# First attention's softmax with per-head exponentials, key copies on all partitions, and loads placed elsewhere in the queue

### Which function is being tuned?

```python
def layer0(x, cond):
    # attention: 16 heads of 32, scores scaled by min(cond, 4)
    scores = einsum('bhqd,bhkd->bhqk', q * beta, k) / sqrt(32)
    attn = softmax(where(causal, scores, min))
    y = (attn @ v) @ Wo.T
    # gated FFN; its three matrices are 16-entry table lookups, 1376 inner rows
    return x + (silu(y @ lut[gate].T) * (y @ lut[up].T)) @ lut[down].T

def layer1(x1):
    h = x1 @ W.T + adapter(x1)          # one low-rank adapter per sequence
    idx = top 8 of each sequence's 64 tokens by h @ w_router, sorted
                                        # 256 chosen rows in all
    sel = h[idx]
    # RMS norm, q/k/v with biases, rope, causal attention of 16 heads of 128 over the
    # chosen rows, output projection, RMS norm, gated FFN of 2048, sigmoid gate
    return x1 + h with the chosen rows replaced
```

### What does the change do?

The maximum is made negative by the reduction and is no longer subtracted by VectorE: it is the bias of the exponential, which ScalarE now runs once per head (64 columns) in place of once per half turn (1024 columns). Keys go to `kbd` by two activations on all 128 partitions with a 0/1 scale per partition, where eight copies of 32 partitions stood; the clearing of `kbd` falls away, and half of `probT` is cleared by VectorE. The order inside ScalarE's and VectorE's turns is new, and the table units are dealt out anew (69 in the eight turns, 67 before). The first half of `x1` is loaded in three pieces, partly ahead of the last stores of y, and the wait for it moves from ahead of an FFN step to the addition that reads it; the splits of y move to later steps. Half of `wq` is loaded in four pieces among the stores of the last four linear tiles, where it was one load after all of them. In the second attention the first exponentials and the first division move ahead by one item, and two waits of TensorE are split.

```diff
-        UNITS_TURN = [6, 10, 9, 10, 9, 10, 9, 4]
-        UNITS_BLOCK = [[3, 3], [5, 5, 5, 4], [4, 4, 4, 4, 3], [4, 4, 4, 4, 3], [5, 5, 5, 4], [5, 5, 5, 4],
+        UNITS_TURN = [8, 8, 10, 9, 10, 9, 10, 7]
+        UNITS_BLOCK = [[2], [4, 4, 4, 4, 3], [4, 3, 5, 4, 3], [4, 3, 4, 4, 4], [5, 5, 4, 5], [5, 4, 5, 5],
                        [4, 4, 4, 4, 3], [4, 4, 4, 4, 3]]
...
+        SPLIT_Y = {1: 1, 4: 2, 7: 3}
...
+            def load_x1(k0, k1):
+                sp.dma_start(x1[:, k0:k1, 0:TOK // 2], xT[:, k0:k1, 0:TOK // 2]).then_inc(x1_in[0], 16)
...
+            sp.wait_ge(s_done, NCA)
+            load_x1(3, 4)
             store_y(NCA - 2)
+            load_idx(2 * GROUPS[1][0] + 3)
             store_y(NCA - 1)
+            load_x1(0, 2)
+            sp.wait_ge(y_stored, 16 * NCA)
+            load_x1(2, 3)
             load_y(NCF - 1)
-            sp.dma_start(x1[:, :, 0:TOK // 2], xT[:, :, 0:TOK // 2]).then_inc(x1_in[0], 16)
-            load_idx(2 * GROUPS[1][0] + 3)
             sp.wait_ge(d_done, 2)
...
+            def store_tiles(c, t):
+                n = NT * c + t
+                sp.wait_ge(h_copied, n + 1)
+                sp.dma_start(tile_rows(h_dram, n), h_tile[:, t % 2, :]).then_inc(h_stored[t % 2], 16)
+                sp.wait_ge(out_added, n + 1)
+                sp.dma_start(tile_rows(out, n), out_tile[:, t % 2, :]).then_inc(out_stored[t % 2], 16)
+
+            with sp.Fori(0, NCF - 1) as c:
                 for t in range(NT):
-                    n = NT * c + t
-                    sp.wait_ge(h_copied, n + 1)
-                    sp.dma_start(tile_rows(h_dram, n), h_tile[:, t % 2, :]).then_inc(h_stored[t % 2], 16)
-                    sp.wait_ge(out_added, n + 1)
-                    sp.dma_start(tile_rows(out, n), out_tile[:, t % 2, :]).then_inc(out_stored[t % 2], 16)
+                    store_tiles(c, t)
+
+            def load_wq(k, n):
+                cols = slice(n * NHQ * HD // 2, (n + 1) * NHQ * HD // 2)
+                sp.dma_start(wq_sb[:, k, cols], wq[:, k, cols]).then_inc(qkv_in, 16)
 
             sp.wait_ge(h_done, NT * (NCF - 1))
-            sp.dma_start(wq_sb[:, 0:2, :], wq[:, 0:2, :]).then_inc(qkv_in, 16)
+            load_wq(0, 0)
+            load_wq(1, 0)
+            store_tiles(NCF - 1, 0)
+            load_wq(0, 1)
+            store_tiles(NCF - 1, 1)
+            load_wq(1, 1)
+            store_tiles(NCF - 1, 2)
+            store_tiles(NCF - 1, 3)
             sp.wait_ge(h_done, NPAIR)
...
-            nc.gpsimd.memset(kbd[:, :, :, :], 0.0).then_inc(zeroed, 1)
-            pool.wait_ge(w_lo, NPARTS)
-            nc.gpsimd.memset(probT[:, :, :, :], 0.0).then_inc(zeroed, 1)
+            nc.gpsimd.memset(probT[:, 1, :, :], 0.0).then_inc(zeroed, 1)
             nc.gpsimd.memset(onesr[:, :], 1.0).then_inc(zeroed, 1)
...
-            pe.wait_ge(rt_copied, 12)
-            pe.wait_ge(qkv_read, 16)
+            pe.wait_ge(qkv_read, 15)
 
             NG2 = NHQ // HG
             for g in range(NG2):
+                if g == 0:
+                    pe.wait_ge(rt_copied, 9)
+                elif g == 1:
+                    pe.wait_ge(rt_copied, 12)
                 if g + 2 < NG2:
                     scores2(g + 2)
...
-                for e in (2 * bank, 2 * bank + 1):
-                    for h in range(4):
-                        src = PS[32 * h:32 * h + 32, k_bank(c) + bank, (e % 2) * CA:(e % 2 + 1) * CA].rearrange("p (b t) -> p b t", b=BC)
-                        ins = nc.scalar.copy(kbd[32 * h:32 * h + 32, e, :, (h % 2) * S:(h % 2 + 1) * S], src)
+                src = PS[:, k_bank(c) + bank, :].rearrange("p (e b t) -> p e b t", e=2, b=BC)
+                for j in range(2):
+                    ins = nc.scalar.activation(kbd[:, 2 * bank:2 * bank + 2, :, j * S:(j + 1) * S], src, ACT.Copy,
+                                               scale=head_sb[:, j:j + 1])
...
-            def exps(c):
-                for t in range(NP_):
-                    act.wait_ge(shifted, 2 * c + t + 1)
-                    pr = prob[:, t, :, :].rearrange("p a b -> p (a b)")
-                    nc.scalar.activation(pr, pr, ACT.Exp).then_inc(exped, 1)
+            def exps(c, t):
+                act.wait_ge(soft, SOFT * c + 3 + t)
+                for h in range(NH0):
+                    ins = nc.scalar.activation(prob[:, t, h, :], prob[:, t, h, :], ACT.Exp, bias=negmax[:, t, h:h + 1])
+                ins.then_inc(exped, 1)
...
-                copy_keys(i + 1, 0)
+                    copy_keys(i + 1, 0)
+                if i in begun_in_turn:
+                    convert(2 * begun_in_turn[i] + 1)
+                exps(i, 0)
                 if i:
                     copy_keys(i + 1, 1)
-                if i in begun_in_turn:
-                    convert(2 * begun_in_turn[i] + 1)
-                exps(i)
+                exps(i, 1)
                 if i == 0:
+                    copy_keys(i + 1, 0)
                     copy_keys(i + 1, 1)
...
-                    if 1 <= n < NCF:
-                        split_y(n)
+                    if n in SPLIT_Y:
+                        split_y(SPLIT_Y[n])
...
-            for r in range(len(ROPED)):
-                if r == 4:
-                    copy_selected(1)
-                copy_turned(r)
-                if r == 4:
-                    root_selected(1)
-
             def exps2(g):
...
+            for r in range(len(ROPED)):
+                if r == 4:
+                    copy_selected(1)
+                if r == 11:
+                    exps2(0)
+                copy_turned(r)
+                if r == 4:
+                    root_selected(1)
...
+            nc.vector.memset(probT[:, 0, :, :], 0.0).then_inc(zeroed_low, 1)
...
-            def subtract_max(i):
-                b0 = SOFT * i
+            def find_max(i):
                 for t in range(NP_):
-                    dve.wait_ge(soft, b0 + 1 + t)
-                    nc.vector.tensor_reduce(rowmax[:, t, :], prob[:, t, :, :], AX, ALU.max).then_inc(soft, 1)
-                for t in range(NP_):
-                    dve.wait_ge(soft, b0 + 3 + t)
-                    nc.vector.tensor_tensor(prob[:, t, :, :], prob[:, t, :, :],
-                                            rowmax[:, t, :].unsqueeze(2).to_broadcast([P, NH0, S]),
-                                            ALU.subtract).then_inc(shifted, 1)
-
-            def sums(i):
-                b0 = SOFT * i + 4
-                for t in range(NP_):
-                    dve.wait_ge(exped, 2 * i + t + 1)
-                    nc.vector.tensor_reduce(rowsum[:, t, :], prob[:, t, :, :], AX, ALU.add).then_inc(soft, 1)
-                for t in range(NP_):
-                    dve.wait_ge(soft, b0 + 1 + t)
-                    nc.vector.reciprocal(rowinv[:, t, :], rowsum[:, t, :]).then_inc(soft, 1)
-
-            def normalise(i):
-                for t in range(NP_):
-                    dve.wait_ge(soft, SOFT * i + 7 + t)
-                    nc.vector.tensor_tensor(prob[:, t, :, :], prob[:, t, :, :],
-                                            rowinv[:, t, :].unsqueeze(2).to_broadcast([P, NH0, S]),
-                                            ALU.mult).then_inc(p_normed, 1)
+                    dve.wait_ge(soft, SOFT * i + 1 + t)
+                    nc.vector.tensor_reduce(negmax[:, t, :], prob[:, t, :, :], AX, ALU.max, negate=True).then_inc(soft, 1)
+
+            def normalise(i, t):
+                dve.wait_ge(exped, 2 * i + t + 1)
+                nc.vector.tensor_reduce(rowsum[:, t, :], prob[:, t, :, :], AX, ALU.add).then_inc(soft, 1)
+                dve.wait_ge(soft, SOFT * i + 5 + 2 * t)
+                nc.vector.reciprocal(rowinv[:, t, :], rowsum[:, t, :]).then_inc(soft, 1)
+                dve.wait_ge(soft, SOFT * i + 6 + 2 * t)
+                nc.vector.tensor_tensor(prob[:, t, :, :], prob[:, t, :, :],
+                                        rowinv[:, t, :].unsqueeze(2).to_broadcast([P, NH0, S]),
+                                        ALU.mult).then_inc(p_normed, 1)
...
-                early = 4 if i and i in made_in_turn else 0
                 if i:
                     split_out(i - 1)
                 scale_and_mask(i)
-                subtract_max(i)
+                find_max(i)
                 if i == NCA - 1:
                     split_y(0)
-                lut_units(u, early)
-                u += early
-                sums(i)
-                normalise(i)
+                elif i:
+                    lut_units(u, 1)
+                    u += 1
+                normalise(i, 0)
+                if 0 < i < NCA - 1:
+                    lut_units(u, 2)
+                    u += 2
+                normalise(i, 1)
...
+                elif c < NCF // 2:
+                    dve.wait_ge(x1_in[0], 48)
+                else:
+                    dve.wait_ge(x1_in[1], 16)
...
-                    if n == GROUPS[0][1] - 1:
-                        dve.wait_ge(x1_in[0], 16)
```

(70 more changed lines are left out.)

### What did one profiled run look like?

One profiled execution on the slowest core, in us unless ns is written; L12 is line 12 of the kernel. 1 busy time (PEld: TensorE's weight loads), 2 busy tenths in 40 slices (PEclk: granted clock), 3 DMA queues, 4 the chain that ended last, 5 costly groups with the idle time before them and its releaser, 6 DMA issues.

```text
span 926.2 us, 13521 instructions
## 1 busy us (share of the span) xinstructions
PE 866.7 (94%) x5384; PEld 723.9 (78%) x5384; DVE 687.6 (74%) x849; ACT 356.2 (38%) x676; POOL 12.9 (1%) x15
## 2 busy tenths in 40 slices
PE   7899999999889899999999999999995999896997
PEld 6798999989777688877878888888784445785996
DVE  5889898999769888898998883444453676776664
ACT  6475766756442212122121212222222012774552
POOL 1100000000000000000000000000000000000000
PEclk9899999999899999999999999999998899997999
DMA  7101111213243101010010101006435424621000
GB/s 265 40 25 64 54 34 41 64 41 100 100 158 126 34 0 35 1 34 17 17 35 10 43 0 58 1 0 261 171 125 209 163 117 161 247 92 45 1 0 23
DMA packets 25553, 69.78 MB, mean 75 GB/s; under 512 B 2976, under 2 KB 11552, under 8 KB 23328
## 3 DMA queue, kind: packets, MB, share of 16 engines
q1 hardware_dynamic: 25024, 67.52, 20.1%
q0 software_dynamic: 480, 1.57, 0.6%
HBM read 55.98 MB, written 13.11 MB: 75 GB/s over the span
## 4 chain that ended last, share of the span: by engine, by line
PE 73%; DVE 16%; issue 3%; ACT 3%; DMA 3%; POOL 0%; SPq 0%; DVEq 0%; ACTq 0%
PE PS L798 22%; PE PS L849 10%; PE PS L983 6%; PE PS L1085 5%; PE PS L642 4%; PE PS L704 4%; PE PS L927 4%; PE PS L1097 2%; PE PS L1026 2%; DVE spare L1452 2%; PE PS L657 1%; PE PS L718 1%; PE PS L727 1%; PE PS L744 1%; PE PS L755 1%
## 5 line engine op out<-in xcount | busy, mean ns | idle before, releaser
L798 PE MATMUL PS<-ys,wtabA 128*128 (+1 forms) x576 | 141.2, 402 | 12.9 <-DVE hf L1675 9.9
L798 PEld LDWEIGHTS PS<-ys,wtabA 128*128 128x128 f32 x576 | 111.8, 195 | 38.2 <-issue 13.0
L1260 ACT ACTIVATE sg<-PS 128x512 f32<-128x512 f32 x42 | 25.1, 599 | 193.0 <-PE PS L798 193.0
L798 PE MATMUL PS<-ys,wtabB 128*128 (+1 forms) x384 | 89.7, 389 | 0.0
L642 PE MATMUL PS<-xs,w_sb 128*128 128x256 f32 x672 | 84.9, 289 | 3.5 <-issue 3.5
L642 PEld LDWEIGHTS PS<-xs,w_sb 128*128 128x128 f32 x672 | 83.4, 197 | 4.8 <-issue 4.8
L798 PEld LDWEIGHTS PS<-ys,wtabB 128*128 128x128 f32 x384 | 72.1, 188 | 15.0
L1675 DVE TENSOR_TENSOR hf<-sg,PS 128x512 f32<-128x512 f32 x42 | 29.0, 690 | 51.9 <-ACT sg L1260 22.1
L849 PE MATMUL PS<-hs,wtabA 128*128 128x512 f32 x272 | 66.6, 389 | 0.0
L849 PEld LDWEIGHTS PS<-hs,wtabA 128*128 128x128 f32 x272 | 51.0, 188 | 10.8 <-issue 0.3
L1452 DVE TENSOR_SCALAR spare<-bit,lut_diff,lut_sb 128x1536 int32<-128x1536 int32 x55 | 58.8, 1087 | 0.0
(11 more groups left out here) (223 smaller groups left out, 1477.3 us busy)
## 6 DMA issues: line engine op xcount, KB each, us to landing
idx_raw<-in_idx SPq DMA_DIRECT2D x22, 384.0 KB, 3.3
y_dram<-yc SPq DMA_DIRECT2D x8, 512.0 KB, 3.6
y_raw<-y_dram SPq DMA_DIRECT2D x4, 1024.0 KB, 7.7
x<-in_xT SPq DMA_DIRECT2D x2, 2048.0 KB, 10.5
wq_sb<-in_wq SPq DMA_DIRECT2D x2, 2048.0 KB, 7.3
h_dram<-h_tile SPq DMA_DIRECT2D x16, 256.0 KB, 2.0
out_rows<-out_tile SPq DMA_DIRECT2D x16, 256.0 KB, 2.0
wo_sb<-in_wo SPq DMA_DIRECT2D x1, 4096.0 KB, 13.3
```

The lines of the kernel that those rows point to most:

```text
L798: mm = nc.tensor.matmul(PS[:, 4 + 2 * (f % 2) + q, :], w[a][:, q * D + k * P:q * D + (k + 1) * P], ys[b][:, k, bass.ds(c * CF, CF)], start ...
```

### How long did it take before?

| what | us |
| --- | --- |
| time, median of 3 runs (926.05 to 928.81) | 928.78 |
| the profiled execution: its own time / its span | 927.96 / 926.2 |
| TensorE busy | 866.7 (94%) |
| VectorE busy | 687.6 (74%) |
| ScalarE busy | 356.2 (38%) |
| mean granted TensorE clock, share of full | 0.972 |
| VectorE, in the turn from 86 us: both subtractions of the maximum | 2.35 |
| ScalarE, at 703.91 us: four activations of 128x128 with a scale | 1.15 |
| TensorE, 8 projection matmuls in the chain at 724.37 us (the second group) | 3.44 |
| TensorE, 24 FFN matmuls in the chain in steady state | 5.44 |
| TensorE, 24 FFN matmuls in the chain at 239.66 us (the first) | 8.45 |

### What was predicted before the run?

The prediction took TensorE to bound the kernel, busy 866.7 of 926.2 us. It summed 12 us (wq), 10 (FFN start) and 1 (second attention) to 23 us, giving 906 us, range 898 to 917.

### What happened to the run time?

Run time went down by 3.8%.

The kernel after takes 891.48 us, a median of 4 runs from 891.34 to 891.64; the kernel before took 927.41 us over the 4 runs now on record (924.95 to 928.81). The ratio is 0.9615, 95% interval 0.959 to 0.964: 36 us, 3.9%, faster.

The account below looks back on a forecast made before the run.

Parts of the forecast that it names:

- its four terms: Whole kernel: 12 us from loading wq, 10 at the FFN's start, 1 in the second attention, nothing separate for the start.
- wq loaded among the last linear tiles, 12 us: Projections of the chosen rows: the 10.1 us wait for wq and the slower eight matmuls behind it go, 12 us.
- That the biases would land in time: Projections of the chosen rows: with wq loaded earlier, the biases should land before the fifth tile needs them.
- x1, 5.4 us of wait and 2 of slow matmuls: FFN start: waiting later for x removes TensorE's longest hf wait, 5.4 us, and about 2 us of slower matmuls.
- The first y and the table units, 2.6 us: FFN start: y's split 2.3 us earlier takes most of a 3.0 us wait; fewer table units give perhaps 1 us.
- The start, which the forecast left out: Start of the kernel: no separate term; only plus or minus 2 us was counted for all turns.
- The second attention, 1 us: Second attention: the earlier first division gives about 1 us.
- The new softmax, plus or minus 2 us: All turns: some 2 us more ScalarE work a turn, interleaved with key copies; total effect plus or minus 2 us.
- The estimate of 0.23 us per exponential: ScalarE in each turn: 32 exponentials of 64 columns at 0.23 us need 7.3 us where two took 2.00.
- 2.4 us for the key copies: ScalarE in each turn: key copies shrink from 6.01 us to four activations, about 2.4 us.
- The rival, 4 us lost in each turn: Eight turns: serial exponentials delay transposes some 4 us each, 32 us against 23, ending near 938 us; slower's chance 0.04.

### Why the prediction missed

The forecast was 906 us, from 898 to 917; the kernel took 891.48. The direction was right, and 36 us came where 23 had been summed. The main cause of the outcome is that four stretches in which TensorE waited, and then ran at a lower clock, were taken away by moving work that is not the softmax. With four such parts alone on the kernel before, 29.8 of the 36 us are there (896.06 us). Taken out of the kernel after one at a time, the load of wq is worth 11.4 us, that of x1 7.7, the order of the second attention 6.2 and the place of a memset 2.4, 27.7 together. What is left comes from the turns' new order, key copies and table units, less what the per-head exponentials cost; that is by subtraction, as these three were not tried one by one.

By the two traces the gain is 4.5 us at the start, 15.3 in the FFN's first steps, 12.1 with wq and 4.9 in the second attention. The forecast had 0, 10, 12 and 1 for them, so three of its four terms were too small.

- wq loaded among the last linear tiles, 12 us: right. It measured 11.4 us put back alone; the wait of 10.1 us and the slow eight matmuls behind it (6.42 us against 3.59) went. That the biases would land in time was wrong: VectorE waits 1.57 us for them and TensorE 1.14.
- x1, 5.4 us of wait and 2 of slow matmuls: right, 7.7 us put back alone, and 8.0 us by the traces where it was added with the other three parts to the kernel before (from the scores of turn 7 to the FFN's ninth group 88.4 us, not 96.3).
- The first y and the table units, 2.6 us: mis-sized, and with the wrong cause. The new turns give 7.3 us there (81.1 us over the same stretch, not 88.4). The forecast held the missing subtraction to be what brings y forward. With the subtraction back alone, the wait for y is 1.1 us, where before it was 3.0. With the old turns and x1 early, it is 3.0, and VectorE's hf and hs cost another 8.7 us where they cost 4.8 after. So 1.1 of the 3.0 us are the subtraction's, and the rest, with hf and hs, comes from the other parts of the new turns. One of them is the number of table units: by the change's own lists the eight turns build 71 and not 69, against 67 before, which leaves the FFN's first steps 2 units of their first block where there were 6. Its share was not measured.
- The start, which the forecast left out: this is a step that failed, as it took the turns as one stretch worth plus or minus 2 us. 4.5 us arose before the second turn. A GpSimd memset of 3.51 us beside a VectorE table unit had made it 4.47 us long, not 1.07; the split of x came late, and TensorE waited 3.53 us and then ran slower. With the memset put back alone, the unit takes 4.46 us, the wait is back, and the kernel takes 893.88 us, 2.4 us more; 3.8 us by the trace until the FFN. The Trainium skill, "SBUF — State Buffer", in "SBUF: two separate sides", says that VectorE in some modes and GpSimd share a pair of ports that the instruction which starts first holds as a lock, while the other blocks. The trace agrees that one blocks: 4.46 less 1.07 is 3.39 us, nearly the memset's 3.51, and the small memset behind it waits in turn until the unit ends (0.96 us for 0.14). Which of the two starts first can't be read from the records: the unit's begins 0.14 us ahead of the memset's, but also 0.08 us ahead of the end of the VectorE instruction before it.
- The second attention, 1 us: mis-sized. Put back alone it costs 6.2 us. The forecast saw only the first division moved by one item. But ScalarE's first exponentials also moved ahead of the last copy, and with them TensorE starts 3.8 us earlier, and its clock over the next 25 us is 1.00 and not 0.86.
- The new softmax, plus or minus 2 us: a cost of 1.8 us by the traces, which is inside the forecast, and of 3.6 us in the times. With subtraction and whole exponentials put back alone the kernel takes 887.89 us, 3.6 us less. The estimate of 0.23 us per exponential was near (3.95 us for 16, 0.25 each), so was 2.4 us for the key copies (2 x 1.24), and the longer chain shows as 5.0 us of waits for probabilities against 3.2, and a 1.7 us wait for oT, in the first turn and the last. The rival, 4 us lost in each turn, did not come: between the scores of turns 1 and 7 the kernel after loses 0.1 us to the kernel before. The other 1.6 us of the 3.6 are a stretch of half clock behind a wait of TensorE at 392 us, which kernels that reach it 2 us earlier or 4 us later, with the same wait, don't have.

The general step that failed was the list of waits and their price. The forecast priced the waits for wq, x and the first y, and left out 3.5 us of wait at the start and 2.9 in the second attention, which stand in the same view of the kernel before. And it added slower matmuls only behind the waits that it priced. The kernel before had 0.972 of the clock, the kernel after 0.991; 14.1 of the 36.7 us between the two spans are TensorE's busy time and not its waits.

### What carries over to other kernels?

Where one engine is busy 94% of the time, list each of its waits by stage, ask for each what stands ahead of the late operand in its engine's or queue's list, and add the slower matmuls behind the wait; TensorE's shorter busy time was 14.1 of 36.7 us here, nearly 40% of the gain. Compare also the duration of one and the same instruction over the run: the one that took four times its usual time here had a neighbour on another engine. And take a change that bundles a new computation with new places for loads apart: here the kernel was 3.6 us faster without the new exponentials (1.8 us of it their own by the traces), and four changes of place brought 29.8.

### What did the runs show of the hardware?

- A GpSimd memset of 128x4096 beside a VectorE instruction with a scalar per partition and a single tensor in SBUF (128x1536, int32) held that one for the whole of the memset: 1.07 us became 4.47 and 4.46 us in two kernels. It shows as a long duration and not as a wait. Not every pair does this: in the kernel before with the four parts, VectorE clears half of probT from 1.24 us on (1.76 us), GpSimd's memset of 128x2048 beside it takes 1.79 us, and the next one of that size, with VectorE idle for most of it, 1.80.
- An exponential of 128x64 with a bias per partition takes 337 ns, and 16 in a row 3.95 us, 247 ns each; one of 128x1024 takes 1.06 us. The Trainium skill, "ScalarE: Activation LUTs", in "What ACT_TABLE_LOAD costs", gives about 280 ns and 0.833 ns per column with such a bias, 93 ns of which overlap; an estimate by it is 333 ns for one and 240 in a row, and the trace agrees.
- Whether the granted clock falls behind a short wait can hang on when the wait comes. In all eight kernels TensorE waits 1.8 to 2.4 us for hf ahead of a group of 24 FFN matmuls. In the four that start these at 392.2, 392.3, 392.7 and 411.4 us, they take 7.32 to 7.36 us; in the four that start them at 390.5, 396.0, 397.5 and 401.7 us, 5.73 to 5.75. That is 1.6 us, and differences of that size between variants are not to be read as the change's own.
